# Moving every residual addition to VectorE and reordering stores, weight pieces, sort blocks and expert ranks in an eight-core attention and expert-FFN kernel

## What was changed

All sixteen additions go to VectorE. The stores of the sums to `out` are made as four large ones behind all sixteen stores of `xn_d`. The ranking no longer waits for the stores; only the writing of `sA` and `sB` waits for those of them that read the same bytes, and the token gather for all. The sort blocks are all made by VectorE, in two halves, and TensorE starts after the first half. The two guessed experts get a bonus in the ranking that makes them first of stream A and first of stream B. The pieces of the guessed expert of stream B are issued one per tile in the first FFN (in the second, three before the ranking and one after it), and the four weight loads for attention b one per tile behind the last tile of stream A.

```diff
+LAST_A = LEAD + 2 * (NA - LEAD) - 1
-POOL_T = (3, 5, 7, 9, 11, 13, 15)
@@ SyncE: stores
-            na, npool = 0, 0
             for t in range(NT):
-                if t in POOL_T:
-                    npool += 1
-                    sp.wait_ge(S["padd"], npool)
-                else:
-                    na += 1
-                    sp.wait_ge(S["xad"], na)
-                sp.dma_start(out=out[128 * t:128 * (t + 1), :],
-                             in_=res[:, t * D:(t + 1) * D]).then_inc(S[f"x1s{t // 4}"], 16)
                 sp.wait_ge(S["xn2"], t + 1)
                 sp.dma_start(out=xn_d[128 * t:128 * (t + 1), :],
-                             in_=xq[t % NP]).then_inc(S[f"xns{min(t, 3)}"], 16)
+                             in_=xq[t % NP]).then_inc(S[f"xns{min(t, 3) if t < NP else 4}"], 16)
+            sp.wait_ge(S["xad"], NT)
+            for q in range(4):
+                sp.dma_start(out=out[512 * q:512 * (q + 1), :].rearrange("(t p) d -> p t d", p=128),
+                             in_=res[:, 4 * q * D:4 * (q + 1) * D].rearrange("p (t d) -> p t d", t=4)
+                             ).then_inc(S[f"x1s{q}"], 16)
@@ TensorE: sort product
-                pe.wait_ge(S["rsb"], g + 1)
-                pe.wait_ge(S["rsp"], 3 * (g + 1))
                 for s in range(2 * NT):
+                    if s % NT == 0:
+                        pe.wait_ge(S["rsb"], 2 * g + 1 + s // NT)
@@ VectorE: additions
                 for t in (2 * p, 2 * p + 1):
-                    if t not in POOL_T:
-                        rt = res[:, t * D:(t + 1) * D]
-                        v.tensor_tensor(rt, rt, abc, ALU.add).then_inc(S["xad"], 1)
+                    rt = res[:, t * D:(t + 1) * D]
+                    v.tensor_tensor(rt, rt, abc, ALU.add).then_inc(S["xad"], 1)
@@ VectorE: ffn(g), start of the ranking
-                if g == 0:
-                    v.wait_ge(S["glm"], NT)
-                    v.wait_ge(S["ldo"], 16)
-                    v.wait_ge(S["oz"], 16)
-                    for b in range(4):
-                        v.wait_ge(S[f"xns{b}"], 16 if b < 3 else 16 * (NT - 3))
...
+                for q, bonus in enumerate((2.0e6, 1.0e6)):
+                    v.tensor_scalar((gbon, key)[q][:, :], gcon[:, 895:903], guess[:, q:q + 1], bonus,
+                                    ALU.is_equal, ALU.mult).then_inc(S["dv"], d.up())
...
+                v.tensor_tensor(gbon[:, :], gbon[:, :], key[:, :], ALU.add).then_inc(S["dv"], d.up())
...
+                if g == 0:
+                    v.wait_ge(S["glm"], NT)
+                    v.wait_ge(S["ldo"], 16)
...
-                v.scalar_tensor_tensor(key[:, :], cnt, 8.0, gcon[:, 895:903], ALU.mult, ALU.subtract)
+                v.scalar_tensor_tensor(key[:, :], cnt, 8.0, gbon[:, :], ALU.mult, ALU.add)
@@ VectorE: sort blocks
-                for b, val in enumerate((hib, lob)):
-                    i = v.tensor_tensor(sB4[:, :, b, :], sE3, over(val, NTI), ALU.mult)
-                i.then_inc(S["rsb"], 1)
+                if g == 0:
+                    v.wait_ge(S["xns3"], 16 * (NP - 3))
+                for half in range(2):
...
+                    v.tensor_tensor(sA3[:, hs, :], iob[:, 0:128].unsqueeze(1).broadcast_to([128, NT, 128]),
+                                    over(srb, 128), ALU.is_equal)
...
+                    for b, val in enumerate((hib, lob, pc1, pc2, pc3)):
+                        i = v.tensor_tensor(sB4[:, hs, b, :], sE3[:, hs, :], over(val, NTI), ALU.mult)
+                    i.then_inc(S["rsb"], 1)
@@ GpSimd: before ffn(0)
-            for n, t in enumerate(POOL_T):
-                if n == 4:
-                    pool.wait_ge(S["vtx"], 1)
-                    for layer in (1, 2):
-                        for piece in range(2):
-                            early(0, layer, piece)
-                rt = res[:, t * D:(t + 1) * D]
-                pool.tensor_tensor(rt, rt, abc, ALU.add).then_inc(S["padd"], 1)
-            pool.wait_ge(S["xn2"], 4)
-            pool.wait_ge(S["x1s0"], 64)
-            early(1, 1, 0)
+            pool.wait_ge(S["vtx"], 1)
+            for layer in (1, 2):
+                for piece in range(2):
+                    early(0, layer, piece)
@@ GpSimd: ffn(g)
                 if g == 1:
                     early(1, 1, 0)
                     early(1, 1, 1)
-                pool.wait_ge(S["rse"], g + 1)
-                spread(2, pc1)
-                spread(3, pc2)
-                spread(4, pc3)
+                    early(1, 2, 0)
...
+                if g == 0:
+                    for b in range(5):
+                        pool.wait_ge(S[f"xns{b}"], (16, 16, 16, 16 * (NP - 3), 16 * (NT - NP))[b])
                 pool.wait_ge(S["rix"], g + 1)
...
                     for q in range(4):
-                        pool.wait_ge(S[f"x1s{q}"], 64)
+                        pool.wait_ge(S[f"x1s{q}"], 16)
                     pool.wait_ge(S["oz"], 16)
-                    early(1, 1, 1)
-                early(1, 2, 0)
-                early(1, 2, 1)
+                    early(1, 1, 0)
+                else:
+                    early(1, 2, 1)
...
-                        elif g == 0 and stream(k) == 0:
-                            pool.dma_start(out=cols(wk_s), in_=rows(wkT)).then_inc(S["cwk"], 16)
...
+                    if g == 0 and k < 3:
+                        early(1, (1, 2, 2)[k], (1, 0, 1)[k])
+                    if g == 0 and LAST_A < k <= LAST_A + 4:
+                        dst, src, done = ((wk_s, wkT, "cwk"), (wv_s, wvbT, "cwv"),
+                                          (wq_s, wqT, "cwq"), (wo_s, woutT, "cwo"))[k - LAST_A - 1]
+                        pool.dma_start(out=cols(dst), in_=rows(src)).then_inc(S[done], 16)
```

More of the change, by code:

```diff
@@ L124, in build_nc @@
         gmx, gsm, gi, pr1, pr2 = [sb(f"gs{i}", (128, NT), F32) for i in range(5)]
-        tls, key, par, exo, efl, eup, rnk = [sb(f"ge{i}", (128, 8), F32) for i in range(7)]
+        tls, key, par, exo, efl, eup, rnk, gbon = [sb(f"ge{i}", (128, 8), F32) for i in range(8)]
         cmp, sam = [sb(f"gm{i}", (128, 64), F32) for i in range(2)]
@@ L290, in build_nc @@
             "zm", "oz", "dv", "bar",
-            "mo1", "sd1", "rs1", "xn1", "us1", "uce", "vm", "vce", "am", "abA", "abV", "padd", "xad",
-            "mo2", "sd2", "rs2", "xn2", "gtp", "gev", "glm", *[f"x1s{i}" for i in range(4)], *[f"xns{i}" for i in range(4)], "vmk", "vct", "vtx",
-            "rz", "rexp", "rmask", "rmm", "rte", "rsb", "rse", "rsp", "rsm", "rix",
+            "mo1", "sd1", "rs1", "xn1", "us1", "uce", "vm", "vce", "am", "abA", "abV", "xad",
+            "mo2", "sd2", "rs2", "xn2", "gtp", "gev", "glm", *[f"x1s{i}" for i in range(4)], *[f"xns{i}" for i in range(5)], "vmk", "vct", "vtx",
+            "rz", "rexp", "rmask", "rmm", "rte", "rsb", "rsm", "rix",
             *[f"gw{l}{s}{p}" for l in (1, 2) for s in "AB" for p in (0, 1)], *[f"gb{i}" for i in range(NB)],
@@ L1094, in _ @@
             added(0)
-            nsum, npool = 0, 0
             for p in range(NT // 2):
@@ L1098, in _ @@
                     added(p + 1)
-                nsum += 2 - (2 * p + 1 in POOL_T)
-                npool += 2 * p + 1 in POOL_T
-                v.wait_ge(S["xad"], nsum)
+                v.wait_ge(S["xad"], 2 * p + 2)
                 stats(2 * p)
-                if 2 * p + 1 in POOL_T:
-                    v.wait_ge(S["padd"], npool)
                 stats(2 * p + 1).then_inc(S["dv"], d.up())
@@ L1118, in ffn @@
                 v.wait_ge(S["ldk" if g == 0 else "ldk2"], 16)
-                if g == 0:
-                    v.wait_ge(S["glm"], NT)
-                    v.wait_ge(S["ldo"], 16)
-                    v.wait_ge(S["oz"], 16)
-                    for b in range(4):
-                        v.wait_ge(S[f"xns{b}"], 16 if b < 3 else 16 * (NT - 3))
-                else:
-                    v.wait_ge(S["tr"], TU["l", NT - 1])
                 lg = pb[5] if g == 0 else lgs
@@ L1132, in ffn @@
                 v.tensor_copy(hib[:, :], gcon[:, 735:767])
+                for q, bonus in enumerate((2.0e6, 1.0e6)):
+                    v.tensor_scalar((gbon, key)[q][:, :], gcon[:, 895:903], guess[:, q:q + 1], bonus,
+                                    ALU.is_equal, ALU.mult).then_inc(S["dv"], d.up())
+                v.wait_ge(S["dv"], d.n)
+                v.tensor_tensor(key[:, :], key[:, :], gcon[:, 895:903], ALU.subtract).then_inc(S["dv"], d.up())
+                v.wait_ge(S["dv"], d.n)
+                v.tensor_tensor(gbon[:, :], gbon[:, :], key[:, :], ALU.add).then_inc(S["dv"], d.up())
+                v.wait_ge(S["dv"], d.n)
+                if g == 0:
+                    v.wait_ge(S["glm"], NT)
+                    v.wait_ge(S["ldo"], 16)
+                else:
+                    v.wait_ge(S["tr"], TU["l", NT - 1])
                 v.tensor_reduce(gmx[:, :], TE(lg), AX.X, ALU.max).then_inc(S["dv"], d.up())
@@ L1184, in ffn @@
```

(47 more changed lines are left out.)

## The program it belongs to

```python
x = L0_attn_a_x                                   # (8, 2048, 1024)
x = x + attn_a(layernorm(x), w_qkv, w_o)
x = x + ffn(layernorm(x), Wg, W1, b1, W2, b2)
x = x + attn_b(layernorm(x), Wq, Wk, Wv, ...)     # conv + delta rule + EMA, 4 heads
x = x + ffn(layernorm(x), Wg, W1, b1, W2, b2)

# attn_a: softmax over an axis of length 1, so every weight is 1 and
#         every token of a batch entry receives the same vector
attention = jax.nn.softmax(attn_logits, axis=1)   # axis 1 is the head axis, 1 head

# ffn: 8 experts, top 2 of each token
probs = jax.nn.softmax(xm @ Wg, axis=-1)
topk_p, topk_i = jax.lax.top_k(probs, 2)
# for each expert e: relu(xs @ W1[e] + b1[e]) @ W2[e] + b2[e], times its probability
# (W1 1024 x 2048, W2 2048 x 1024), added to the token's row
```

## The kernel as it stood

| what | value |
|---|---|
| median of 3 runs | 2558.25 us (2551.68 to 2664.82) |
| profiled execution, its own time | 2549.32 us |
| span of its slowest core (core 0) | 2547.8 us |
| spans of cores 1 to 7 | 2496.8, 2468.4, 2465.2, 2464.9, 2478.6, 2455.0, 2526.9 us |
| PE busy in core 0 | 2023.5 us (79%) |
| DVE, ACT, POOL busy in core 0 | 881.5, 711.9, 892.2 us |
| DMA share of core 0, 120 to 180 us and 180 to 240 us | 1.00 and 0.23 |

### Its profile

One profiled execution on the slowest core, in us unless ns is written; L12 is line 12 of the kernel. 1 busy time (PEld: TensorE's weight loads), 2 busy tenths in 40 slices (PEclk: granted clock), 3 DMA queues, 4 the chain that ended last, 5 costly groups with the idle time before them and its releaser, 6 DMA issues.

```text
span 2547.8 us, 53918 instructions; the slowest of 8 cores (2455.0 to 2547.8 us)
## 1 busy us (share of the span) xinstructions
PE 2023.5 (79%) x20714; PEld 1554.3 (61%) x20714; DVE 881.5 (35%) x2271; ACT 711.9 (28%) x1743; POOL 892.2 (35%) x1008
## 2 busy tenths in 40 slices
PE   1302599999968854999999999988427999999996
PEld 1202377777745542888888888876225777777763
DVE  4705122222212212455565565554251222222210
ACT  3400022111201101455555555553201111122110
POOL 0405254554424310232332232233054545554531
PEclk9656799999978976999999999997568999999998
DMA  9592533333696685000110100104353333747655
GB/s 216 153 211 46 97 52 60 52 56 51 115 174 99 105 161 93 26 26 31 53 37 31 59 30 32 42 22 106 100 113 76 55 57 52 156 83 125 118 96 100
DMA packets 95065, 214.41 MB, mean 84 GB/s; under 512 B 52496, under 2 KB 53712, under 8 KB 89696
## 3 DMA queue, kind: packets, MB, share of 16 engines
q0 software_dynamic: 77808, 158.66, 35.4%
q1 hardware_dynamic: 17008, 52.29, 5.9%
HBM read 1448.79 MB, written 66.58 MB: 595 GB/s over the span
## 4 chain that ended last, share of the span: by engine, by line
PE 67%; DMA 14%; DVE 5%; issue 4%; ACT 4%; SPq 2%; POOL 2%; another core or an unknown queue 1%; DVEq 0%; POOLq 0%; ACTq 0%
PE pb L482 20%; PE pb L459 20%; PE pb L722 5%; PE pb L519 5%; DMA wB<-w2f,ix 3%; DMA wB<-w1f,ix 3%; PE pb L737 3%; PE pbt L702 2%; DMA wA<-w1f,ix 2%; DMA mix<-woT 2%; SPq L335 2%; PE pb L473 1%; PE pb L633 1%; PE pbt L442 1%; PE pb L639 1%
## 5 line engine op out<-in xcount | busy, mean ns | idle before, releaser
L459 PE MATMUL pb<-mix,wA 128*128 128x128 bf16 x5120 | 303.5, 223 | 69.0 <-DMA wA<-w1f,ix 66.8
L1313 DVE TENSOR_SCALAR mix<-pb,b1c 128x128 bf16<-128x128 f32 x624 | 175.9, 344 | 524.5 <-PE pb L459 524.4
L459 PEld LDWEIGHTS pb<-mix,wA 128*128 128x128 bf16 x5120 | 299.8, 100 | 78.7 <-issue 70.4
L459 PE MATMUL pb<-mix,wB 128*128 128x128 bf16 x4864 | 287.8, 223 | 43.1 <-DMA wB<-w1f,ix 43.1
L853 ACT ACTIVATE mix<-pb,b1c 128x128 bf16<-128x128 f32 x624 | 178.4, 368 | 499.2 <-PE pb L459 499.2
L459 PEld LDWEIGHTS pb<-mix,wB 128*128 128x128 bf16 x4864 | 284.3, 100 | 53.1 <-issue 44.8
L482 PE MATMUL pb<-wB,mix 128*128 128x512 bf16 x1216 | 281.6, 391 | 33.1 <-DMA wB<-w2f,ix 33.1
L482 PE MATMUL pb<-wA,mix 128*128 128x512 bf16 x1280 | 288.0, 383 | 11.3 <-DMA wA<-w2f,ix 11.3
L841 ACT ACTIVATE mix<-pb,gy 128x512 f32<-128x512 f32 x78 | 53.6, 688 | 738.6 <-PE pb L482 738.6
L1300 DVE TENSOR_SCALAR mix<-pb,gy 128x512 f32<-128x512 f32 x78 | 58.6, 751 | 559.1 <-PE pb L482 559.1
L482 PEld LDWEIGHTS pb<-wB,mix 128*128 128x128 bf16 x1216 | 118.5, 100 | 193.8 <-issue 66.8
(11 more groups left out here) (317 smaller groups left out, 2965.3 us busy)
## 6 DMA issues: line engine op xcount, KB each, us to landing
wB<-x SPq DMA_DIRECT2D x8, 1024.0 KB, 21.6
out<-wB SPq DMA_DIRECT2D x16, 512.0 KB, 4.6
Crtile<-out SPq DMA_DIRECT2D x16, 512.0 KB, 3.4
Crr<-out SPq DMA_DIRECT2D x16, 512.0 KB, 4.9
out<-Crr SPq DMA_DIRECT2D x16, 512.0 KB, 2.6
xn_d<-mix SPq DMA_DIRECT2D x16, 256.0 KB, 8.1
xn_d<-Cx3n SPq DMA_DIRECT2D x16, 256.0 KB, 3.1
mix<-wvT POOLq DMA_DIRECT2D x1, 2048.0 KB, 31.3
```

The source lines that it names most:

```text
L459: i = pe.matmul(pb[q][:, cc * 128:(cc + 1) * 128], w1[:, o:o + 128], xT[k % 2][:, c * 128:(c + 1) * 128], start=(c == 0), stop=(c == 7))
L1313: i = v.tensor_scalar(hT[k % 2][:, m * 128:(m + 1) * 128], pb[q][:, cc * 128:(cc + 1) * 128], b1c[k % NB][:, m:m + 1], 0.0, ALU.add, ALU.max)
```

## Timing with the edit

The kernel now needs 3.0% less time.

The changed kernel takes 2478.54 us (median of 9 runs, 2470.98 to 2511.9) against 2552.82 us for the kernel before (median of 10 runs): a ratio of 0.9703, 95% interval 0.9689 to 0.9716, faster by 3.0%. The profiled execution took 2475.83 us; the cores' spans are 2473.9, 2429.3, 2390.3, 2385.8, 2398.7, 2395.2, 2391.0 and 2393.3 us. Core 0 is still the slowest and is 73.9 us shorter; core 7 is 133.6 us shorter and now as fast as its neighbours. In some executions of either kernel the cores of one die show a lower granted clock and the time is some per cent longer; all ratios and intervals here leave such executions out, and timelines are compared only between cores whose die was not slowed.

The account below looks back on a forecast made before the run. At the first FFN's start the limit was taken to be a chain of stores, ranking, sort and weight queue, not TensorE. For core 0: 2558 - 75 - 9 - 10 = 2464 us, range 2425 to 2505.

Parts of the forecast that it names:

- The ranking starts some 50 us earlier, near 135 to 140 us: First FFN's start: ranking can begin once the last block's logits are there, near 135 to 140 us, some 50 us earlier.
- The second tile starts near 205 to 215 us, behind one piece and not three, 12 to 14 us a piece: First FFN: second tile's load queues behind one piece of wB, not three, so it starts near 205 to 215 us.
- The other pieces hide under tiles of 15 us: First FFN: the wB pieces not ahead of the second tile were to be hidden under tiles of 15 us.
- 70 to 80 us: First FFN's start: the gain claimed on every core from earlier ranking and fewer queued pieces, 70 to 80 us.
- The additions and sort products on VectorE come out even, a few us gained: Before the first FFN's tiles: seven more additions cost at most 12 us, 13.2 us of sort products leave GpSimd; about even.
- The second FFN's wait of 18.2 us halves: Second FFN's start: the wait of 18.2 us for the second tile should halve.
- Core 7's wait of 45.3 us goes with the bonus, without touching the time: Second FFN: core 7's 45.3 us from a missed guess should go, as guesses hit; core 7 isn't the slowest.
- Spreading the loads of attention b gives perhaps 10 us: Loads of attention b: spreading them was claimed to give perhaps 10 us more.
- The strongest case for the other side: Core 0: small expert forced first, switches fall into tiles without alternation, late stores eat the head start; about 2620 us; slower 0.03.

## Review

### Why the prediction was right, and where its terms were off

The forecast was faster, 2464 us with a range of 2425 to 2505 us; measured were 2478.54 us. Point by point, with the times of core 0, which sets the time:

**The main cause.** The kernel is 74 us shorter because the first FFN starts earlier: its tile 6, from which the tiles of both kernels come every 15.14 us, starts at 295.73 us, not 362.72 us, 67.0 us earlier. Undoing the parts one at a time moves tile 6 back by 26.9 us (the ranking waits for the stores of the normalised blocks again), 26.4 us (all four pieces of the second weight set ahead of the tiles), 7.3 us (each sum stored ahead of its normalised block) and 6.1 us (seven additions on GpSimd). On core 3 the same four give 26.5, 22.0, 8.7 and 5.7 us, where the change gained 60.3 us. These are prices of each part alone and not shares of the gain; that they add to 66.7 us on core 0 is in part chance. The run for the pieces puts four ahead of tile 1 where the kernel before had three (tile 1 waited 46.04 and 36.98 us), so it overstates that part by up to 9 us, and the sort products' move to VectorE, worth about 3 us by two traces, is in none of the four. In the time of the whole kernel the first cost 22 us (2500.65 us), the second 26 us (2504.77 us), the third about 8 us (ratio 0.9734 against 0.9703, with intervals that overlap), and the fourth nothing that the intervals show (2482.43 us). So two moves make most of the gain, each of them work or transfers taken out of a serial stretch: the ranking now runs while stores are under way, and only one of the pieces stands in GpSimd's queue ahead of tile 1's load.

**The ranking starts some 50 us earlier, near 135 to 140 us.** Right, and earlier still: 130.94 us, before 190.51 us. Put back behind the stores it started at 163.15 us with the new order of the stores and at 173.09 us with the old one. But the forecast named no wait between the ranking and the tiles, and there were two. The sort blocks, which lie in bytes that stores still read, waited 8.1 us for them, and the token gather, issued while the large stores were under way, kept TensorE waiting 13.54 us and not 6.87 us. So of some 60 us 48.3 us reached tile 0; that this is near the 50 us of the forecast is luck, an early start set against two waits that it did not count.

**The second tile starts near 205 to 215 us, behind one piece and not three, 12 to 14 us a piece.** Right: 204.94 us. With all four pieces ahead of it, it waited 46.04 us, 11.5 us a piece. The wait is for a load that moves nothing, since the same expert is already there: its completion comes later the more transfers are issued ahead of it on GpSimd's queue (4.74 us of wait behind one, 36.98 behind three, 46.04 behind four). The Trainium skill ("DMA: Bandwidth & Descriptors", SWDGE vs HWDGE vs iDMA) says that GpSimd's DMAs have one queue context only; these three waits agree with that.

**The other pieces hide under tiles of 15 us.** This step failed in part. The five steps from tile 1 to tile 6 took 90.79 us with the pieces spread, 78.37 us with the pieces all ahead, so 12.4 us were paid for them: tiles 3 and 4 waited 5.44 and 3.66 us for weights, and GpSimd, which issues in order, stood 18.77 us at the last piece with the next loads unissued. That is why the start of the first FFN gave 67 us at tile 6 where 70 to 80 us were forecast on every core (79.8 us was true only at tile 1); on core 3 it gave 60.3 us.

**The additions and sort products on VectorE come out even, a few us gained.** Right as far as it is measured: 6.1 us at tile 6 with seven additions put back, and about 3 us for the sort products. An addition took 1.69 us on VectorE beside GpSimd and 1.22 us alone, so sixteen cost 18.8 us against 15.1 us for nine; a sort product cost 3.53 us beside GpSimd and 2 x 0.80 us alone. The Trainium skill ("SBUF — State Buffer", Who interferes with whom) says that a VectorE instruction with two inputs in on-chip memory contends with a GpSimd instruction that reads there; these rows agree. The change's most visible edit, no additions on GpSimd, is its smallest part.

**The second FFN's wait of 18.2 us halves.** Right: 9.3 us, and between tile 0 and tile 1 of that FFN 9.1 us were gained.

**Core 7's wait of 45.3 us goes with the bonus, without touching the time.** Right: 7.2 us; without the bonus 49.1 us. Core 0 waited 7.1 us with and without it.

**Spreading the loads of attention b gives perhaps 10 us.** This term failed: it gives nothing clear of the scatter. With the loads put back, core 0 was 11.1 us later at the last tile but only 1.0 us later at attention b, counted from tile 36, where kernels that are alike there differ by 3.4 us. The loads that left tiles 35 and 36 now run beside the last tile, which waited 13.28 and 6.61 us for its second layer's weight pieces, where it waited 8.72 and 4.91 us with the loads put back. The forecast priced where the loads had been and not where they went.

**The sum.** The forecast took 75, 9 and 10 us, 94 us in all, off the median of 2558 us then known; measured are 67, 9 and about 0 us, 76 us, and the time fell by 74.3 us from a median of 2552.82 us. So the gain was put 20 us too high, 10 us by the attention b loads and 8 us by the start of the first FFN, and the starting value 5 us too high, which by luck hid some of it. Two smaller moves of the gain on core 0, from 67.0 to 70.9 us between tiles 6 and 36 and from 71.1 to 66.8 us through attention b, are about as large as the differences between traces of kernels that are alike there (up to 3.7 and 4.1 us). The strongest case for the other side, a small expert put first on core 0 by the bonus, did not occur: on one chip core 0 took 506.8 us from tile 6 to tile 36 with the bonus and 506.5 us without it.

### What to carry to other kernels

When an in-order queue feeds a pipeline, move transfers out of the stretch ahead of the first tile, and then price where they land: a piece per tile was worth 26 us here against all four ahead and still cost 12, and loads moved from one tile to the next were worth nothing that the traces show. Look for work that waits for more than it reads: the ranking waited for stores that touch none of its bytes, and letting it go was worth 22 us. Judge a change of many parts by its gain at fixed points of the work, and undo the parts one at a time; the part in the name of the change may be the smallest.

### What was not expected of the hardware

SyncE stood long at a store in either order: 36.08 us at one store of a sum before, and 31.37 us over the four large stores at the end, 27.45 us of them at a single one. The order did not lift that; only what waited for it changed.

A transfer that moves nothing cost as much as the queue ahead of it, 46.04 us behind four pieces. And with the late large stores under way TensorE waited 13.54 us for the first token gather, against 6.92 us with the stores in the old order, already done by then; that gave back most of the 9.0 us by which the sort had started earlier.
